# A macaron block on eight cores: fewer warming products, zeros in a wait of the middle, v cleared later, and the order of all four engines laid out anew

**Trace summary.** One profiled execution on the slowest core, in us unless ns is written; L12 is line 12 of the kernel. 1 busy time (PEld: TensorE's weight loads), 2 busy tenths in 40 slices (PEclk: granted clock), 3 DMA queues, 4 the chain that ended last, 5 costly groups with the idle time before them and its releaser, 6 DMA issues.

```text
span 148.4 us, 3323 instructions; the slowest of 8 cores (144.3 to 148.4 us)
## 1 busy us (share of the span) xinstructions
PE 131.8 (89%) x1286; PEld 84.0 (57%) x1286; DVE 119.9 (81%) x248; ACT 70.4 (47%) x122; POOL 56.8 (38%) x78
## 2 busy tenths in 40 slices
PE   6996996999998996699999999979999999999810
PEld 2343534665566763365787778846764766565500
DVE  6947999988994996977979968999759858997630
ACT  4174445764449379549962414112426743344400
POOL 2015579303577057661220682021504850363000
PEclk9999999999999999879999999999999999999985
DMA  4899971000000000000000000000000000210031
GB/s 140 192 285 284 123 185 66 4 0 0 0 4 2 0 2 0 0 4 0 0 4 7 0 4 0 4 0 4 0 4 0 0 0 4 87 54 0 2 108 49
DMA packets 4836, 6.03 MB, mean 41 GB/s; under 512 B 464, under 2 KB 3792, under 8 KB 4816
## 3 DMA queue, kind: packets, MB, share of 16 engines
q1 hardware_dynamic: 4816, 5.77, 15.2%
HBM read 4.72 MB, written 1.05 MB: 39 GB/s over the span
## 4 chain that ended last, share of the span: by engine, by line
PE 71%; DVE 13%; issue 4%; ACT 4%; POOL 3%; DVEq 0%; POOLq 0%
PE ps L1201 24%; PE ps L1291 11%; PE ps L1270 10%; PE ps L1206 6%; PE ps L1388 5%; PE ps L1412 4%; PE ps L1219 2%; PE ps L1350 2%; PE ps L1406 2%; DVE stats L735 2%; POOL xr L354 2%; ACT xT L473 2%; PE ps L1340 1%; DVE wu L675 1%; DVE xn L722 1%
## 5 line engine op out<-in xcount | busy, mean ns | idle before, releaser
L375 POOL TENSOR_TENSOR hT<-h,hT 128x512 f16<-128x512 f32 x19 | 22.5, 1184 | 23.5 <-ACT hT L487 23.0
L1291 PE MATMUL ps<-wd,hT 128*128 128x256 f16 x184 | 23.6, 273 | 1.9 <-DVE wd L679 1.3
L1270 PE MATMUL ps<-xT,wg 128*128 128x512 f16 x92 | 23.6, 379 | 0.0
L1201 PE MATMUL ps<-xT,wu 128*128 128x512 f16 x92 | 23.6, 379 | 0.0
L1291 PEld LDWEIGHTS ps<-wd,hT 128*128 128x128 f16 x184 | 17.8, 98 | 8.6 <-issue 1.8
L487 ACT ACTIVATE hT<-h 128x512 f16<-128x512 f32 x23 | 14.3, 628 | 16.4 <-DVE h L824 16.2
L480 ACT ACTIVATE silu<-ps 128x512 f32<-128x512 f32 x24 | 14.1, 591 | 14.0 <-PE ps L1270 11.2
L824 DVE SCALAR_TENSOR_TENSOR h<-ps,silu 128x512 f32<-128x512 f32 x23 | 15.5, 686 | 4.3 <-PE ps L1201 1.8
L1201 PE MATMUL ps<-xT,wqkv 128*128 128x512 f16 x48 | 12.0, 390 | 2.7 <-ACT elu_r L506 2.7
L1201 PEld LDWEIGHTS ps<-xT,wu 128*128 128x128 f16 x92 | 9.0, 98 | 8.0
L1270 PEld LDWEIGHTS ps<-xT,wg 128*128 128x128 f16 x92 | 8.9, 98 | 8.1 <-DVE xT L813 0.2
(11 more groups left out here) (119 smaller groups left out, 227.6 us busy)
## 6 DMA issues: line engine op xcount, KB each, us to landing
xr<-x SPq DMA_DIRECT2D x4, 256.0 KB, 5.8
wg<-w_gate SPq DMA_DIRECT2D x3, 256.0 KB, 8.0
wu<-w_up SPq DMA_DIRECT2D x3, 256.0 KB, 8.2
wd<-w_down SPq DMA_DIRECT2D x1, 768.0 KB, 10.6
wqkv<-w_qkv SPq DMA_DIRECT2D x1, 768.0 KB, 13.5
out<-xr SPq DMA_DIRECT2D x3, 256.0 KB, 2.3
wo<-w_out SPq DMA_DIRECT2D x1, 256.0 KB, 13.4
out<-xr SPq DMA_DIRECT2D x2, 128.0 KB, 4.2
```

The costliest lines, as they stand in the source:

```text
L375: nc.gpsimd.tensor_tensor(hT16[:, s // KF, s % KF, 1, :], h32[:, n % 2, :], hT16[:, s // KF, s % KF, 0, :], ALU.subtract).then_inc(h_lo_do ...
L1201: last = nc.tensor.matmul(dst, stationary, moving, start=(i == 0), stop=(i == len(terms) - 1))
L1270: last = nc.tensor.matmul(ps[:, GATE_BANK[n], :], stationary, moving, start=(i == 0), stop=(i == len(terms) - 1))
L1291: last = nc.tensor.matmul(dst, part, (wd16 if split else wd)[:, k, :], start=(k == 0 and r == 0 and t % 2 == 0), stop=(k == KF - 1), skip_ ...
```

**Timings so far.**

| | before |
|---|---|
| time, median of 3 runs | 149.73 us (149.67 to 150.01) |
| time of the profiled execution | 150.22 us |
| span of its slowest core, first to last instruction | 148.4 us |
| PE, TensorE products | 131.8 us, 89% of the span |
| DVE, VectorE | 119.9 us, 81% |
| ACT, ScalarE | 70.4 us, 47% |
| POOL, GpSimd | 56.8 us, 38% |
| PE in the chain that ended last | 71% of the span |

**Reference program.**

```python
def _layernorm(x, axis=-1, eps=1e-05):
    m = jnp.mean(x, axis=axis, keepdims=True)
    v = jnp.var(x, axis=axis, keepdims=True)
    return (x - m) / jnp.sqrt(v + eps)
...
    def _L0_attn_ref(x, qkv_w, qkv_b, out_w, out_b):
...
        qkv = x @ qkv_w + qkv_b
        q, k, v = jnp.split(qkv, 3, axis=-1)
...
        q_prime = jax.nn.elu(q) + 1.0
        k_prime = jax.nn.elu(k) + 1.0
        kv_prod = jnp.einsum('bhld,bhle->bhlde', k_prime, v)
        kv_cumsum = jnp.cumsum(kv_prod, axis=2)
        context = jnp.einsum('bhld,bhlde->bhle', q_prime, kv_cumsum)
        k_cumsum = jnp.cumsum(k_prime, axis=2)
        norm = jnp.einsum('bhld,bhld->bhl', q_prime, k_cumsum)
        output = context / (norm[..., None] + EPS)
        output = output.transpose(0, 2, 1, 3).reshape(b, l, e)
        return output @ out_w + out_b

    def _L0_ffn_ref(x, w_gate, w_up, w_down):
...
        gate = jnp.einsum('bsd,hd->bsh', x, wg)
        up = jnp.einsum('bsd,hd->bsh', x, wu)
        h = jax.nn.silu(gate) * up
        return jnp.einsum('bsh,dh->bsd', h, wd)
    x = L0_attn_x
    x = x + 0.5 * _L0_ffn_ref(_layernorm(x, axis=-1), L0_ffn_w_gate, L0_ffn_w_up, L0_ffn_w_down)
    x = x + _L0_attn_ref(_layernorm(x, axis=-1), L0_attn_qkv_w, L0_attn_qkv_b, L0_attn_out_w, L0_attn_out_b)
    x = x + 0.5 * _L0_ffn_ref(_layernorm(x, axis=-1), L0_ffn_w_gate, L0_ffn_w_up, L0_ffn_w_down)
    return x
```

**Modification.** Warming takes 19 zero products in bank 1 in place of 26 in bank 2. GpSimd clears the two halves of `v_tok` at two later points (`clear_v`) in place of once at its start, and its bias additions `add_b_out` move behind other steps. TensorE runs nine zero products (`keep_clock(3, 9)`) ahead of the first score product, which now stands before the projections of the second half. ScalarE loads its silu table and copies the first transposed tile before it converts the gate weights. VectorE's comparison and decision move between its last products. The order of the other steps of all four engines is moved too, the waits follow the new order, and every table of banks is new. The work of each step is as before. The diff, cut to its core:

```diff
-QK_BANK = ((5, 7, 2, 3), (5, 7, 6, 0))
-V_BANK = ((0, 1), (0, 7))
...
-OUT_BANK = ((7, 6), (1, 3))
...
+QK_BANK = ((2, 7, 4, 1), (5, 2, 7, 0))
+V_BANK = ((6, 2), (0, 1))
...
+SC_BANK = ((3, 4, 6, 7), (3, 4, 5, 6), (3, 4, 5, 6), (3, 4, 5, 6), (3, 4, 5, 6), (2, 3, 4, 5), (2, 3, 4, 5), (2,
+    3, 4, 5))
+NUM_BANK = (2, 7, 2, 7, 7, 6, 7, 2)
+CHECK_BANK = 2
+
+WARM = (19, 2)
 
@@ -338,9 +338,10 @@
                 for i, (most, fewest) in enumerate(LIMITS):
                     nc.gpsimd.memset(upper[:, i:i + 1], most)
                     nc.gpsimd.memset(lower[:, i:i + 1], fewest).then_inc(pool_consts_ready, 1)
-                for h in range(2):
-                    for t in range(T):
-                        nc.gpsimd.memset(v_tok[:, h, t], 0.0).then_inc(v_zeroed, 1)
+
+            def clear_v(h):
+                for t in range(T):
+                    nc.gpsimd.memset(v_tok[:, h, t], 0.0).then_inc(v_zeroed, 1)
 
             def pow_rstd(b, at):
...
@@ -397,6 +398,8 @@
                 lo_of_h(split, b, 0)
                 lo_of_h(split, b, 1)
                 pow_rstd(b, 2)
+                if split:
+                    clear_v(0)
...
+                    clear_v(1)
+                lo_of_h(split, b, 10)
+                odd_q(b, 0, 0)
                 add_b_out(b, 0)
-                lo_of_h(split, b, 10)
                 pow_rstd(b, 4)
-                odd_q(b, 0, 0)
-                add_b_out(b, 1)
                 odd_q(b, 0, 1)
...
                 add_states(b, 1)
                 pow_rstd(b, 5)
                 lo_of_o(split, b, 4)
+                add_b_out(b, 1)
                 lo_of_o(split, b, 5)
                 lo_of_o(split, b, 6)
...
@@ -549,106 +554,106 @@
             def program(split, b):
                 root_of(b, 0)
                 root_of(b, 1)
-                if split:
-                    gate16(0)
                 load_table(ACT.Silu)
                 copy_xt(split, b, 1, 0)
                 if split:
+                    gate16(0)
+                copy_xt(split, b, 1, 1)
+                if split:
                     gate16(1)
-                copy_xt(split, b, 1, 1)
-                if split:
...
@@ -1048,112 +1053,112 @@
                 first_ln_apply(b)
                 second_ln_apply(b)
                 lo_of_xt(split, b, 1, 0)
-                if split:
+                lo_of_xt(split, b, 1, 1)
+                if split:
+                    up16(1)
                     masks()
-                lo_of_xt(split, b, 1, 1)
-                if split:
-                    up16(1)
+                gate_times_up(split, b, 0)
+                if split:
                     up16(2)
-                gate_times_up(split, b, 0)
                 gate_times_up(split, b, 1)
                 ln_stats(b, 2)
                 gate_times_up(split, b, 2)
                 if split:
...
                 scan(b, 0, 0)
-                q_or_k(b, 0, 3)
+                mask_low(b, 0)
+                mask_high(b, 0)
                 scan(b, 0, 1)
                 q_or_k(b, 1, 0)
+                mask_low(b, 1)
+                mask_high(b, 1)
                 v_bank(split, b, 1, 0)
-                mask_high(b, 0)
-                mask_low(b, 0)
                 q_or_k(b, 1, 1)
+                mask_states(b, 0)
+                mask_high(b, 2)
+                mask_low(b, 2)
                 q_or_k(b, 1, 2)
-                mask_high(b, 1)
+                reciprocals(b, 0)
+                q_or_k(b, 1, 3)
                 scan(b, 1, 0)
-                mask_low(b, 1)
-                reciprocals(b, 0)
-                mask_states(b, 0)
+                mask_high(b, 3)
+                normalise(split, b, 0)
                 v_bank(split, b, 1, 1)
-                mask_low(b, 2)
-                mask_high(b, 2)
-                normalise(split, b, 0)
...
+                gate_times_up(split, b, 21)
                 if split:
                     largest_qkv()
-                gate_times_up(split, b, 21)
+                gate_times_up(split, b, 22)
                 if split:
                     largest_out()
-                    compare_with_limits()
-                gate_times_up(split, b, 22)
-                if split:
-                    decide()
                 lo_of_h(split, b, 22)
                 last_gate_times_up(split, b, 0)
+                if split:
+                    compare_with_limits()
                 last_gate_times_up(split, b, 1)
                 lo_of_last_h(split, b, 0)
+                if split:
+                    decide()
                 lo_of_last_h(split, b, 1)
                 residual(split, b, 3, 0)
                 last_residuals(split, b)
@@ -1435,13 +1441,13 @@
                                  start=True, stop=True).then_inc(flags_counted, 1)
 
             def program(split, b):
-                keep_clock(2, WARM[0])
+                keep_clock(1, WARM[0])
                 if split:
                     pe.wait_ge(const_steps, 5)
                 transpose_xn(b, 1, 0)
                 keep_clock(4, WARM[1])
+                transpose_xn(b, 1, 1)
                 first_gate(split, b, 0)
-                transpose_xn(b, 1, 1)
                 first_up(split, b, 0)
                 first_gate(split, b, 1)
                 first_up(split, b, 1)
...
+                pe.wait_ge(h_done, b * N_H + 12 + 2)
+                project_qk(split, b, 0, 3)
+                xt_read(split, b, 6)
+                transpose_xn(b, 4, 0)
+                pe.wait_ge(lin_done, b * N_PROJ + 1)
                 project_v(split, b, 0, 1)
-                pe.wait_ge(h_done, b * N_H + 12 + 2)
-                project_qk(split, b, 0, 2)
-                xt_read(split, b, 6)
-                project_qk(split, b, 0, 3)
                 pe.wait_ge(res_done, b * N_DN + 3)
-                transpose_xn(b, 4, 0)
+                transpose_xn(b, 4, 1)
                 pe.wait_ge(res_done, b * N_DN + 4)
-                transpose_xn(b, 4, 1)
-                pe.wait_ge(lin_done, b * N_PROJ + 1)
+                pe.wait_ge(lin_done, b * N_PROJ + 3)
+                pe.wait_ge(v_done, b * N_VP + 1)
+                keep_clock(3, 9)
+                score(b, 0)
+                xt_read(split, b, 7)
                 project_qk(split, b, 1, 0)
-                pe.wait_ge(v_done, b * N_VP + 1)
+                pe.wait_ge(lin_done, b * N_PROJ + 4)
+                transpose_k(b, 0, 0)
+                pe.wait_ge(v_done, b * N_VP + 2)
+                project_qk(split, b, 1, 1)
+                xt_read(split, b, 8)
                 project_v(split, b, 1, 0)
-                pe.wait_ge(lin_done, b * N_PROJ + 2)
-                project_qk(split, b, 1, 1)
-                pe.wait_ge(v_done, b * N_VP + 2)
-                pe.wait_ge(lin_done, b * N_PROJ + 4)
-                xt_read(split, b, 7)
-                score(b, 0)
-                xt_read(split, b, 8)
-                project_qk(split, b, 1, 2)
+                pe.wait_ge(low_masked, b * N_CH + 1)
                 pe.wait_ge(lin_done, b * N_PROJ + 5)
-                transpose_k(b, 0, 0)
-                pe.wait_ge(v_done, b * N_VP + 3)
-                project_qk(split, b, 1, 3)
-                pe.wait_ge(low_masked, b * N_CH + 1)
                 pe.wait_ge(high_masked, b * N_CH + 1)
                 score(b, 1)
+                transpose_k(b, 0, 1)
                 pe.wait_ge(lin_done, b * N_PROJ + 6)
-                transpose_k(b, 0, 1)
-                pe.wait_ge(lin_done, b * N_PROJ + 7)
                 past_and_values(b, 0)
                 pe.wait_ge(ktok_done, b * N_VP + 1)
-                denominators(b, 0)
-                pe.wait_ge(lin_done, b * N_PROJ + 8)
                 key_value_products(b, 0)
...
                 pe.wait_ge(silu_done, b * N_GU + 21)
-                if split:
-                    count_flags()
-                pe.wait_ge(silu_done, b * N_GU + 22)
                 gate(split, b, 23)
-                down(split, b, 21)
+                down(split, b, 20)
                 pe.wait_ge(h_done, b * N_H + 21 + 2)
                 up(split, b, 23)
+                down(split, b, 21)
+                pe.wait_ge(silu_done, b * N_GU + 22)
+                if split:
+                    count_flags()
                 down(split, b, 22)
                 last_down(split, b, 0)
                 last_down(split, b, 1)
```

More of the change, by code:

```diff
@@ L38 @@
 NL = len(LIMITS)
[L41 to L44, removed]
[L45 to L57 removed]
+XT_BANK = ((0, 1), (0, 2), (4, 5), (5, 0), (0, 1), (6, 7))
+GATE_BANK = (2, 4, 6, 0, 2, 4, 1, 2, 4, 1, 5, 7, 0, 0, 5, 0, 3, 0, 2, 5, 7, 2, 1, 7)
+UP_BANK = (3, 5, 7, 1, 3, 7, 0, 3, 7, 2, 6, 1, 1, 3, 7, 2, 5, 3, 6, 0, 3, 6, 4, 3)
+DOWN_BANK = ((5, 6), (0, 3), (1, 4), (0, 5))
+QK_BANK = ((2, 7, 4, 1), (5, 2, 7, 0))
+V_BANK = ((6, 2), (0, 1))
+KT_BANK = ((1, 7), (0, 1))
+RT_BANK = ((0, 0), (0, 1))
+OUT_BANK = ((1, 1), (4, 6))
+ST_BANK = (1, 0)
+DEN_BANK = (1, 6)
```

(149 more changed lines are left out.)

190 lines of the change are left out of this document (94 added, 96 removed).

**After the run.** New time over old: 0.957, so faster.

The changed kernel takes 143.38 us (median of 4, 143.17 to 143.60) against 149.75 us of the kernel before on the same chip: a ratio of 0.957, 95% interval 0.955 to 0.959, or 6.4 us less.

The account below looks back on a forecast made before the run. The prediction took the tensor engine (PE) to bound the kernel. Its terms, 2.0 + 1.4 - 0.4 - 0.8 = 2.2 us less, gave 147.5 us, range 145.2 to 150.4 us.

Parts of the forecast that it names:

- the clearing of v: Up to 15.2 us: moving GpSimd's 3.75 us of memsets from beside DVE's casts, with earlier second transposes, gains 0.7 us together.
- the two losses: About 0.4 us lost at the end by comparison and decision between DVE's last products, some 0.8 us in reordered attention's waits.
- The start: Up to 15.2 us: fewer zero products, second transposes freed from the first gate product and v cleared later gain 2.0 us.
- the warming: Before the first transposes: seven fewer zero products gain 1.3 us, at most the 2.0 us between tile and transposes.
- The clock of the middle: Behind PE's middle wait, granted clock 0.68 for 5.40 us loses about 1.7 us; nine zeros and reordering regain 1.4 us.
- The wait itself: PE's middle wait of 2.7 us for a ScalarE elu result: no gain counted.

**Why the prediction was wrong.**

Faster was right, but 147.5 us was forecast, 2.2 us less, and 6.4 us less was measured, outside the range from 145.2 us.

**The main cause.** The new order makes every core faster, and the late clearing of v and the zeros keep some of the cores from falling behind. With the new order alone (26 warming products, v cleared early, no zeros in the middle) the best core took 140.9 to 141.4 us and the slowest 145.4 to 146.5 us, against 144.5 to 144.9 us and 147.2 to 147.8 us in the kernel before on the same chip: the best core gained some 3.5 us, and the time only 1.5 us (a ratio of 0.990). With the whole change the cores took 140.3 to 141.3 us and the time fell by 6.4 us. In the changed kernel the clearing put back early cost 3.7 us, the zeros taken out 1.4 us, the seven warming products put back 0.2 us, by the medians (4.1, 2.1 and 0.7 us by the ratios). These don't add up: all three put back together cost 4.9 us by the ratios (0.990 against 0.957), and in the profiled execution only one of the eight cores, the slowest, had both a long conversion and the loss of clock in the middle.

Two steps failed: the clearing of v was counted at less than 0.7 us, and the new order was to lose 1.2 us in the attention and at the end, where it gained. On the slowest core the first full gate product came 2.3 us earlier, a wait of 1.3 us for the down weights and 1.7 us of clock in the middle went, the end of the attention idled 0.9 us less and PE's end 1.0 us less, and the middle waited 0.2 us more: 7.0 us in place of 2.2 us. Of the 4.8 us between them 3.1 us lie in the two losses and 1.3 us in the wait for the down weights, which the clearing had caused: with the clearing late in the old order it was gone from every core.

**The start, forecast at 2.0 us.** Its part for the warming was 1.3 us; put back, the seven products cost 0.2 us by the medians (0.7 us by the ratios), and the first full gate product came 0.7 us later. PE had soon to wait for the tile anyway, 0.5 us on the slowest core. Yet the first full gate product came 2.3 us earlier on the slowest core, and as much on average (14.7 to 12.4 us). In the new order with 26 products it came at 13.0 us, so 1.7 us of that belong to the order. The forecast had 0.7 us for that and the clearing together. So the sum of 2.0 us came close by luck: the warming was put too high and the order too low. That the second transposes no longer stand behind a gate product is the likely reason; it was not measured alone.

**The clearing of v, counted within 0.7 us.** This term was mis-sized. The prediction saw GpSimd's 3.75 us of memsets beside VectorE's conversions and treated them as a small slowing. In the changed kernel with the clearing early, one conversion took 3.33 us on four cores and 0.55 us on the others. On each of the four PE then waited 1.9 us for the down weights, a wait that the changed kernel does not have, and on three of them its clock fell behind that, to 0.58 from 24 to 27 us on the slowest. The slowest core pays, so the bad case is the price. The Trainium skill, "SBUF — State Buffer", section "Who interferes with whom", says that VectorE and GpSimd have one pair of ports in common which is held exclusively, that a cast or a tensor_scalar can use it and that who issues first goes first. By that rule a conversion is blocked and not merely slowed; the trace agrees, as the long one ends 0.27 us behind the last memset, and where it is short the memsets take 4.46 us in place of 3.76 us. But the rule has the pair held for one instruction, here a memset of 0.47 us, and the long conversion waited for all that were left of the eight; the measurement decides.

**The clock of the middle, forecast at 1.4 us.** This was right in size. The changed kernel without the zeros took 144.78 us against 143.38 us, and four of its cores lost 1.6 to 1.7 us each behind a wait of 1.8 us. Each lost nothing or all of it. The wait itself was counted at nothing, and that held: with the zeros taken out PE waited 0.9 us for a normalised tile and 1.8 us for kT there, 2.7 us together, as before.

**The losses, forecast at 1.2 us.** They did not come. The attention was to lose 0.8 us in new waits; PE idled 0.42 us of its last 17 us, where it had been 1.29 us, and so it was on all eight cores, with the new order alone too. The end was to lose 0.4 us by the comparison and the decision between VectorE's last products; instead a wait of 0.6 us ahead of the last down product went, on all eight cores and with the new order alone too. A down product now stands behind the last up, which is likely why; it was not measured alone. With the 1.7 us of the start these make some 3.2 us of the 3.5 us that the new order gave its best core.

**Order and parts need each other.** All three parts in the old order gave 150.3 us, 0.7% slower than without. The late clearing there lay beside VectorE's four normalising instructions, 5.05 us in place of 3.2 us, and with the bias addition ahead of the low part of h10, for which PE waited 2.1 to 2.5 us, and behind that wait the clock fell on five of the eight cores. With the low part ahead of both, the late clearing gave 1.8 us (147.37 us measured), and with the zeros 2.5 us (a ratio of 0.984), still with 26 warming products. The changed kernel has 3.9 us more than that (a ratio of 0.957 against 0.984). The prediction added terms as if each stood alone. How the gain of the new order divides among its single moves was not measured.

**What to carry to other kernels.**

On many cores look at the span of each before the profile of one: a spread of 4 us says that something is won or lost by chance on each core, and the slowest pays for it. A long run of GpSimd memsets belongs where VectorE does no conversion or scaling from SBUF to SBUF, and ahead of nothing that TensorE waits for. A wait like those of 1.8 and 2.7 us here is worth filling with zeros where it can't be removed, since behind it another 1.6 us of clock went on two to six of the eight cores. And a part that gains in one order can lose in another: look for the wait that it makes elsewhere before the parts are added up.

**What the runs showed of the hardware.**

- A conversion of 128x512 integers to float16 on VectorE took 0.42 us alone, and 0.55 or 3.33 us beside a run of eight GpSimd memsets (3.76 us, 0.47 us each). The long one, 0.27 us behind the last memset, waited not for one of them but for all that were left of the run.
- Four xn instructions took 3.2 us with the clearing elsewhere and 5.05 us on five cores with four memsets, 1.92 us together, beside them: 1.84 us more, nearly the length of the memsets. On the other three cores they took 4.4 us.
- After a wait of 1.8 us the clock fell on four cores of eight in one kernel and on three in another. After one of 2.7 us it fell on six in the profiled execution of the kernel before and on two with the clearing late and the low part first. What it then cost was nearly the same each time, 1.6 to 1.7 us.
- Nine zero products, 1.9 us, in such a wait kept the clock at its level on all eight cores, in the changed kernel and in the old order with the clearing late and the low part first.
